# The shared expert's products of chunks 2 and 3 set among the sorted pairs of the first layer

## What was changed

The ten steps of the shared expert for the chunks 2 and 3 leave their places behind the pairs. One of them is put behind the pairs 1, 3, 5, ..., 19 each: the three `sup` and two `sdn` of chunk 2 behind the pairs 1 to 9, those of chunk 3 behind the pairs 11 to 19. No step is added or dropped, and the functions that the steps call are as before.

```diff
     out += columns + r1[:4] + shared[1][up:]
+    fill = shared[2] + shared[3]
     for qq in range(-2, B * NQ0):
         out += pair_steps(qq)
+        if qq % 2 == 1:
+            out += fill[qq // 2:qq // 2 + 1]
         if qq == -2:
...
-    out += norm_steps(0) + shared[2][:up] + shared[3][:up] + lat[0][:2] + shared[2][up:]
+    out += norm_steps(0) + lat[0][:2]
     stats, last = [norm_steps(1)[2 * c:2 * c + 2] for c in range(2)], norm_steps(1)[4:]
     for c in range(2):
         for half in range(2):
             out += [("comb", 1, 4 * c + 2 * half + i) for i in range(2)] + stats[c][half:half + 1]
         if c == 0:
-            out += lat[0][2:4] + shared[3][up:]
+            out += lat[0][2:4]
     out += lat[0][4:] + last + lat[1] + lat[2]
```

## The computation

```python
h = _masked_grouped_mm(routed_in.astype(jnp.bfloat16), w_up.astype(jnp.bfloat16), onehot)
h = jnp.square(jax.nn.relu(h.astype(jnp.bfloat16)))
routed_out = _masked_grouped_mm(h.astype(jnp.bfloat16), w_down.astype(jnp.bfloat16), onehot)
hs = jnp.square(jax.nn.relu(xf @ shared_w_up.T))
shared_out = hs @ shared_w_down.T
...
out = combined.reshape(-1, TOP_K, dim).sum(axis=1) + shared_out
```

## Where the time went without the edit

| | before |
|---|---|
| median of 3 runs | 1038.9 us |
| lowest, highest | 1027.9, 1040.73 us |
| profiled execution: its own time | 1027.48 us |
| profiled execution: span | 1025.7 us |
| PE busy, share of the span | 834.1 us, 81% |
| DVE busy | 655.2 us, 64% |
| ACT busy | 505.6 us, 49% |
| POOL busy | 374.1 us, 36% |
| mean granted TensorE clock | 0.906 |

### One profiled run, no edit

One profiled execution on the slowest core, in us unless ns is written; L12 is line 12 of the kernel. 1 busy time (PEld: TensorE's weight loads), 2 busy tenths in 40 slices (PEclk: granted clock), 3 DMA queues, 4 the chain that ended last, 5 costly groups with the idle time before them and its releaser, 6 DMA issues.

```text
span 1025.7 us, 15931 instructions
## 1 busy us (share of the span) xinstructions
PE 834.1 (81%) x5260; PEld 493.6 (48%) x5260; DVE 655.2 (64%) x1645; ACT 505.6 (49%) x789; POOL 374.1 (36%) x437
## 2 busy tenths in 40 slices
PE   4757889999989876985779999999967399999800
PEld 2424433333556754642334444444543388988700
DVE  2487377777428577788788888888454633346523
ACT  1231236677653587343136666666654156665500
POOL 7681600000005546658112222222116674064165
PEclk9888969999979899998779999999989599999955
DMA  5112762532404244127665666885005799798553
GB/s 144 25 62 52 160 127 41 78 44 42 134 4 166 68 138 129 46 73 137 144 89 125 132 118 123 164 165 144 2 1 198 315 302 293 238 305 277 188 164 102
DMA packets 133104, 134.90 MB, mean 132 GB/s; under 512 B 13936, under 2 KB 116512, under 8 KB 131872
## 3 DMA queue, kind: packets, MB, share of 16 engines
q1 hardware_dynamic: 123920, 107.66, 41.7%
q0 software_dynamic: 9104, 26.23, 8.7%
HBM read 73.92 MB, written 65.82 MB: 136 GB/s over the span
## 4 chain that ended last, share of the span: by engine, by line
PE 61%; DVE 13%; POOL 9%; issue 6%; DMA 5%; ACT 4%; SPq 1%; DVEq 0%; POOLq 0%; ACTq 0%
PE ps L1637 11%; PE ps L1659 10%; PE ps L1620 8%; PE ps L1575 6%; PE ps L1586 5%; POOL sorted_x L787 3%; POOL oN L868 3%; PE ps L1562 3%; DMA ks<-k_parts 2%; PE ps L1760 2%; PE ps L1693 2%; PE ps L1750 2%; PE ps L1647 2%; POOL sorted_x L812 2%; DVE mA L928 1%
## 5 line engine op out<-in xcount | busy, mean ns | idle before, releaser
L1336 ACT ACTIVATE arena<-ps 128x1024 f32<-128x1024 f32 (+5 forms) x288 | 240.6, 881 | 157.5 <-PE ps L1620 156.2
L1659 PE MATMUL ps<-ks,arena 96*128 96x307 bf16 (+4 forms) x640 | 183.0, 335 | 26.8 <-DMA ks<-k_parts 18.6
L1620 PE MATMUL ps<-arena,ks 97*128 97x512 bf16 (+5 forms) x576 | 152.6, 349 | 3.0 <-DMA arena<-mT 2.4
L928 DVE TENSOR_REDUCE mA<-ps 128x1 f32<-128x512 f32 (+3 forms) x216 | 135.4, 665 | 28.8 <-PE ps L1664 19.6
L1637 PE MATMUL ps<-arena 128*32 128x512 f32 (+5 forms) x1152 | 135.4, 542 | 1.9 <-ACT arena L1336 0.6
L1659 PEld LDWEIGHTS ps<-ks,arena 96*128 96x128 bf16 x640 | 57.6, 99 | 152.2 <-issue 46.4
L928 DVE TENSOR_REDUCE mbf<-ps 128x1 bf16<-128x307 f32 x256 | 103.5, 472 | 19.9 <-PE ps L1659 19.2
L1266 DVE COPY tail<-wbig 128x512 f32 x128 | 55.6, 435 | 82.0 <-issue 48.2
L868 POOL DMA_INDIRECT oN<-sorted_y,wk_sb x64 | 61.8, 965 | 95.4 <-DMA sorted_y<-tail 66.1
L754 POOL TENSOR_TENSOR post<-eps 128x1 f32<-128x1 f32 x64 | 12.3, 193 | 195.1 <-ACT arena L1336 195.1
L1575 PE MATMUL ps<-tail 128*128 128x128 f32 x512 | 69.6, 279 | 8.2 <-issue 5.5
(11 more groups left out here) (225 smaller groups left out, 1420.6 us busy)
## 6 DMA issues: line engine op xcount, KB each, us to landing
ks<-sorted_x SPq DMA_DIRECT2D x64, 256.0 KB, 4.0
sorted_y<-tail SPq DMA_DIRECT2D x64, 256.0 KB, 3.1
sorted_x<-wk_sb SPq DMA_DIRECT2D x10, 1280.0 KB, 8.8
arena<-q_parts SPq DMA_DIRECT2D x96, 128.0 KB, 5.0
wbig<-in_e_w SPq DMA_DIRECT2D x8, 1024.0 KB, 16.2
q_parts<-arena SPq DMA_DIRECT2D x16, 384.0 KB, 2.5
ks<-k_parts SPq DMA_DIRECT2D x48, 128.0 KB, 7.3
sorted_x<-wk_sb SPq DMA_DIRECT2D x2, 1792.0 KB, 11.7
```

Source lines behind the costliest of these rows:

```text
L928: nc.vector.tensor_reduce(o, ps[:, bank, 0:per * w].rearrange("p (j k) -> p j k", j=per), AX.X, ALU.max).then_inc(free[bank], 1)
L1336: nc.scalar.activation(pT[0:n, g % 2, 2 * pair:2 * pair + 2, 0:w], ps[0:n, 2 * pair:2 * pair + 2, 0:w], ACT.Exp).then_inc(p_in[layer], 1)
L1620: mm = pe.matmul(ps[0:n, 2 * pair + j, 0:w], ks[0:QROWS + 1, a, hd, c * chunk:c * chunk + n], qs[0:QROWS + 1, a, hd, qh * QW + q0:qh * QW ...
L1659: mm = pe.matmul(ps[:, bank, j * w:(j + 1) * w], qs[0:QROWS, a, hd + j, qt * P:(qt + 1) * P], ks[0:QROWS, a, hd + j, k0:k0 + w], start=(j ...
```

## A guess before measuring

The prediction took the gathers, not TensorE, to bound the kernel behind the pairs. About 11 us lost between the pairs minus 3 us back gave about 8 us, under 1%; it said 1045 us, range 1031 to 1060.

## On the chip

New time over old: 1.0094, so slower.

| | before | after |
|---|---|---|
| median (15 runs each) | 1036.49 us | 1044.83 us |
| lowest, highest | 1027.9, 1045.66 us | 1038.27, 1054.55 us |
| profiled execution: its own time, span | 1027.48, 1025.7 us | 1044.75, 1043.0 us |
| PE busy | 834.1 us, 81% | 844.5 us, 81% |
| DVE busy | 655.2 us, 64% | 655.7 us, 63% |

The ratio is 1.0094, with a 95% interval of 1.0064 to 1.0125: slower by about 9.7 us, within 2%. The spans differ by 17.3 us, which is more. Ahead of the first pair, where both kernels have the same order of steps, the trace after is already 5.74 us late (the first pair's down products start at 355.06 us against 349.32).

The account below looks back on a forecast made before the run.

Parts of the forecast that it names:

- The gathers, not TensorE, bound the stretch behind the pairs: Behind the pairs: products of about 21 us run under GpSimd's sixteen gathers; moving them leaves the first piece about 31 us behind.
- The last pair moves out by about 11 us: Between the pairs: about 21 us of products added, half of TensorE's idle time usable; last pair, gathers, pieces about 11 us later.
- About 3 us come back as the stalled gather goes: Gathers behind the pairs: one takes 4.00 us, neighbours 0.94, beside VectorE's shared squares; these leave, about 3 us come back.
- A lower clock costs 0 to 2 us: Behind the pairs: TensorE idle under the gathers may restart at a lower clock, but VectorE paces the pieces; 0 to 2 us.
- Slower by over 2%, 1063 us, if nothing of the fills hides: Between the pairs: fills hold the loop throughout, all 21 us precede the gathers, clock costs a few us more; chance 0.10.

Follow-up runs that it names:

- the sixth: The changed kernel with only the six up steps of chunks 2 and 3 between the pairs, the four down steps back behind them; 1043.06 us, ratio 1.0073.

## Review

### Why the prediction came out as it did

The main cause of the 9.7 us: behind the last pair the shared products had run beside the gathers that GpSimd runs one behind another, and now they stand ahead of these gathers, in a loop that they hold up. The last pair comes 15.0 us later, the gathers and what hangs on them give back 4.3 us, and the sum is 10.7 us in the traces, 9.7 us (6.6 to 13) in the times. With the ten shared steps left out of the kernel altogether it takes 1034.34 us against 1035.69 for the kernel before, a ratio of 0.9983 (0.9950 to 1.0015): where they stood, the 21 us of products and the other engines' part of these steps cost at most half a per cent.

**The gathers, not TensorE, bound the stretch behind the pairs.** For the changed kernel this is shown: 21 us of further products put back behind its pairs, for which no other engine waits, left its stages as they were (105.27 against 105.37 us from the first pair to the first piece). Of the kernel before, of which it was forecast, it is not quite true. There VectorE waited for TensorE's last shared product, and from then on worked without a wait up to the first piece at 443.96 us:

```profile
438.07 0.69 DVE L1070 TENSOR_TENSOR h<-ps,h 128x512 f32<-128x512 f32 x1 [1.91 <-PE ps L1760]
```

Its last gather started at 438.47 us. In the changed kernel, without such a product, the first piece follows the last gather after 4.48 us; by that, an estimate, the gathers alone would have let it start at about 442.9 us. So the chain through the products was the longer one, by about 1 us.

**The last pair moves out by about 11 us.** The direction was right; the size is the term that was off, 15.0 us measured. The prediction took half of TensorE's 17.5 idle microseconds in the pairs as usable; by its own numbers that leaves 21 - 8.75, about 12 us, not 11, and even that was too little, as the idle time fell by only 4.7 us. The failed step is to take half of TensorE's idle time as room, whatever it waited for. Of the 21.1 us idle in the whole stretch of the pairs, 14.9 us were waits for VectorE's weight copies, and every engine takes its part of the steps in the order of one list, so VectorE waits for the fill's product and ScalarE's relu before it copies the next weights. The gap moves behind the fill instead of taking it in: 16.0 us of such waits after the change. With the same products on TensorE, but with no engine waiting for another's part of them, the pairs grew by 3.5 us only, and the kernel took 1032.97 us, a ratio of 0.9973 (0.9942 to 1.0003). With the waits kept and the work on them taken out they grew by 11.8 us, ratio 1.0063 (1.0023 to 1.0103). So of the 15.0 us, 3.5 are TensorE's own load, 8.2 the waits in order, and 3.3 the added relus, squares and additions, each good to about 1 us. The 8.2 us stand in the times as well, as the two intervals lie apart; that VectorE's late copies make up most of them is read from the traces, where TensorE's waits for weights are 13.3 us with the waits kept and 6.7 us without. The Trainium skill, page "TensorE: Matmul & The Clock Gate", section "Architectural detail: the array is 16× 32×32, not 1× 128×128", says that ScalarE and VectorE take their queues strictly first in, first out; the trace agrees, with 1.86 us in which VectorE stood ahead of a square while copies whose turn came later were not begun.

**About 3 us come back as the stalled gather goes.** Right in its size: the gathers take 18.72 instead of 22.15 us, 3.4 us less. Another 1.0 us comes back between the last gather and the first piece, where VectorE no longer waits for a product; the forecast had put this at nothing. With only the up products, their relus and their squares moved among the pairs, the gathers already took 19.12 us; the normalisation and the additions that stayed don't stall them. That it is the squares, and not the relus, is read from their place beside the stalled gather. The Trainium skill, page "SBUF — State Buffer", section "Who interferes with whom", says that a VectorE instruction with two inputs in SBUF contends with a GpSimd instruction that reads SBUF. The trace of the kernel before agrees in so far as a gather beside such squares took 4.00 us and the one ahead of it 0.94 us. But a gather beside VectorE's additions of gathered rows, which also have both inputs in SBUF, took 1.07 us, and why the one is held up so much more than the other no run here shows.

**A lower clock costs 0 to 2 us.** Behind the pairs nothing was lost: the granted clock between 420 and 460 us was 0.79 on average where TensorE was left idle (0.50, the lower level of 1.2 GHz, from 440 to 445 us, behind 5.66 us without a product) and 1.00, the upper level of 2.4 GHz, with the products put back, but from the first piece to the first scores of the next layer both take 45.4 us, as the kernel before does (45.51 us). Between the pairs a low clock did show: the first fill, at a granted clock of 0.55 shortly after a wait of 3.4 us, took 3.36 us, and later fills of the same shape 1.88 us.

**Slower by over 2%, 1063 us, if nothing of the fills hides.** This did not come: 15.0 of 21 us, not all, lengthened the pairs, and the gathers gave 4.3 us back.

The time of 1045 us met 1044.83 us in part by luck. The pairs lost 4 us more than forecast and what follows gave 1.3 us more back, so the stages add up to 10.7 us and not to 8, while the medians of the fifteen runs happen to lie 8.3 us apart. The forecast stood on a median of three runs, 1038.9 us, from which it took some 2 us by judgement; the median of the fifteen came out 2.4 us lower.

### What to carry to other kernels

Before work is moved from one stage to another, ask what runs beside it where it is: work that keeps an engine almost fully busy can cost next to nothing there, when another engine's queue ends at about the same time. Idle time of one engine in a pipelined loop is not free room for work that other engines of the loop must consume in order: a wait behind the new step holds up what feeds the next round, and the gap opens again behind it. Where such a fill is wanted, its consumers' steps could be put behind the loop's own feeding steps (here the square behind the weight copies), which was not tried here.

### What the hardware showed beside that

The same list of steps ahead of the first pair took very different times in the seven kernels, of which one execution each was profiled: the first pair's down products started at 349.32, 355.06, 359.01, 354.88, 359.28, 364.91 and 358.34 us, a spread of 15.6 us, and of 10.0 us without the sixth, about as much as the effect studied. Where this comes from stays open. Two traces are best compared from the last common event ahead of the change, not from the start of the span.
